# A two-layer hybrid network on one core: the experts phase written out chunk by chunk, the next chunk's normalisation and routing placed among this chunk's experts, and the weights loaded during attention

## What was changed

The weights get SBUF of their own for the time of attention and are loaded there. The hardware loops become straight code over the 16 chunks. Mean, variance, logits, turned weights and the begun sum of chunk g + 1 follow the second projection of experts 0, 1, 2, 4 and 5 of chunk g, with the matching pieces on ScalarE and VectorE; the next chunk's first two hidden projections follow its experts 6 and 7. `n`, `weight` and `acc` are doubled. The sum is begun in PSUM by a product of the tokens with the identity and one of the weights with the biases, in the banks of `stat` and `small`, and copied to `acc`. ScalarE's tables are loaded by explicit instructions. The core of the diff:

```diff
@@ -1140,6 +1140,7 @@
                 s.start(sp)
             sp.dma_start(w_h[:, :, 0:DM], w["W"].rearrange("(k p) n -> p k n", p=P)).then_inc(loaded, 16)
             sp.dma_start(a_cols[:, :], w["a"].rearrange("(c p) n -> p (c n)", p=P)).then_inc(loaded, 16)
+            load_ahead(sp)
             sp.wait_ge(loaded, 32)
+class ExpertWeights:
...
+    def __init__(self, nc, ctx):
+        sb = lambda name, shape: ctx.enter_context(nc.sbuf_tensor(name, shape, F32))
+        self.router = sb("router", [NE, DM])
+        self.w1 = sb("w1", [P, NE, KC, DM])
+        self.w2 = sb("w2", [P, NE, KC, DM])
+        self.b1 = sb("b1", [P, NE, KC])
+        self.b2 = sb("b2", [NE, DM])
+        self.loaded = ctx.enter_context(nc.semaphore("moe_loaded"))
+
+    def load(self, sp, w):
+        sp.dma_start(self.router[:, :], w["router_w"]).then_inc(self.loaded, 16)
+        sp.dma_start(self.b1[:, :, :], w["b1"].rearrange("e (k p) -> p e k", p=P)).then_inc(self.loaded, 16)
+        sp.dma_start(self.b2[:, :], w["b2"]).then_inc(self.loaded, 16)
+        sp.dma_start(self.w1[:, :, :, :], w["w1"].rearrange("e (k p) n -> p e k n", p=P)).then_inc(self.loaded, 16)
+        sp.dma_start(self.w2[:, :, :, :], w["w2"].rearrange("e (k p) n -> p e k n", p=P)).then_inc(self.loaded, 16)
+
+    ALL = 16 * 5
+
...
-            sp.dma_start(w1[:, :, :, :], w["w1"].rearrange("e (k p) n -> p e k n", p=P)).then_inc(loaded, 16)
-            with sp.Fori(0, CHUNKS) as g:
-                wait_apart(sp, acc_step, g, 2 + TILES * NE, passed)
-                sp.dma_start(rows[g], acc[:, :, :]).then_inc(stored.sem, 16)
+            for g in range(CHUNKS):
+                sp.wait_ge(acc_added.sem, acc_added.at(g, TILES * NE))
+                sp.dma_start(rows[g], acc[:, g % 2]).then_inc(stored.sem, 16)
...
-            with pe.Fori(0, CHUNKS) as g:
-                t = tokens(g)
-
-                wait(pe, rstd_step, g, 0)
...
+            def mean(g):
+                pe.wait_ge(acc_begun.sem, acc_begun.at(g, 0))
...
-                wait(pe, squared, g, 1)
+
+            def variance(g):
+                pe.wait_ge(squared.sem, squared.at(g, 1))
...
-                wait(pe, n_ready, g, 1)
-                wait(pe, weight_t_kept, g, 0)
+            def logits(g):
+                pe.wait_ge(n_ready.sem, n_ready.at(g, 1))
+                pe.wait_ge(acc_begun.sem, acc_begun.at(g, 0))
...
-                wait(pe, acc_step, g, 0)
-                wait(pe, x_held, g, 1)
+            def turn_weights(g):
+                pe.wait_ge(weight_ready.sem, weight_ready.at(g, 1))
...
+                last.then_inc(weight_turned.sem, 1)
+
+            def begin_acc(g):
+                pe.wait_ge(weight_t_kept.sem, weight_t_kept.at(g, 1))
+                pe.wait_ge(rstd_step.sem, rstd_step.at(g, 1))
+                pe.wait_ge(x_held.sem, x_held.at(g, 1))
                 for i in range(TILES):
                     for k in range(KC):
-                        last = nc.tensor.transpose(y_tile[i][:, k * P:(k + 1) * P], held[:, k, i * P:(i + 1) * P],
-                                                   ident[:, :])
-                last.then_inc(x_turned.sem, 1)
-
-                wait(pe, weight_ready, g, 1)
+                        nc.tensor.matmul(init_tile[i][:, k * P:(k + 1) * P], held[:, k, i * P:(i + 1) * P], ident[:, :],
+                                         start=(k == 0), stop=False, skip_group_check=True)
+                    last = nc.tensor.matmul(init_tile[i], weight_t[:, i * P:(i + 1) * P], ew.b2[:, :],
+                                            start=False, stop=True, skip_group_check=True)
+                last.then_inc(init_made.sem, 1)
+
+            def hidden(g, e):
+                pe.wait_ge(n_ready.sem, n_ready.at(g, 1))
+                pe.wait_ge(h_done.sem, h_done.at(g, KC * (e - 1)))
...
+                last.then_inc(h_made.sem, 1)
+
+            def answer(g, e):
+                pe.wait_ge(h_done.sem, h_done.at(g, KC * (e + 1)))
+                pe.wait_ge(acc_added.sem, acc_added.at(g, TILES * e))
...
+
+            FRONT = {0: mean, 1: variance, 2: logits, 4: turn_weights, 5: begin_acc}
+            mean(0)
+            variance(0)
+            logits(0)
+            hidden(0, 0)
+            turn_weights(0)
+            hidden(0, 1)
+            begin_acc(0)
+            for g in range(CHUNKS):
                 for e in range(NE):
-                    wait(pe, h_done, g, KC * (e + 1))
-                    wait(pe, acc_step, g, 2 + TILES * e)
+                        hidden(g, e + 2)
+                    elif g + 1 < CHUNKS:
+                        hidden(g + 1, e + 2 - NE)
...
-            with act.Fori(0, CHUNKS) as g:
+            def square(g):
+                act.wait_ge(centred.sem, centred.at(g, 1))
+                act.wait_ge(var_made.sem, var_made.at(g, 0))
+                nc.scalar.activation(sq[:, :, :], n[:, g % 2], ACT.Square).then_inc(squared.sem, 1)
+
+            def deviation(g):
+                nc.scalar.preload_act_table_set("natural_log_exp_and_others")
+                act.wait_ge(var_made.sem, var_made.at(g, 1))
+                act.wait_ge(n_ready.sem, n_ready.at(g, 0))
                 nc.scalar.activation(rstd[:, :], stat[:, 0:HALF], ACT.Ln, bias=eps5[:, 0:1]).then_inc(rstd_step.sem, 1)
-                wait(act, rstd_step, g, 1)
+                act.wait_ge(rstd_step.sem, rstd_step.at(g, 1))
                 nc.scalar.activation(rstd[:, :], rstd[:, :], ACT.Exp, scale=-0.5).then_inc(rstd_step.sem, 1)
-                wait(act, route_step, g, 7)
+
+            def exponential(g):
+                nc.scalar.preload_act_table_set("natural_log_exp_and_others")
+                act.wait_ge(route_step.sem, route_step.at(g, 7))
                 nc.scalar.activation(logit[:, :, :], logit[:, :, :], ACT.Exp).then_inc(top_exp.sem, 1)
+
+            def gelu_set():
+                nc.scalar.preload_act_table_set("gelu_and_others")
+
+            square(0)
+            deviation(0)
+            exponential(0)
+            gelu_set()
+            for g in range(CHUNKS):
                 for e in range(NE):
-                    wait(act, h_made, g, e + 1)
-
-                    wait(act, y_made, g, e - 1)
+                    act.wait_ge(h_made.sem, h_made.at(g, e + 1))
+                    act.wait_ge(y_made.sem, y_made.at(g, e - 1))
                     for m in range(KC):
                         nc.scalar.activation(hg[:, e % 2, m, :], h_bank[:, e % 2, m, 0:HALF], ACT.Gelu,
-                                             bias=b1[:, e, m:m + 1]).then_inc(h_done.sem, 1)
+                                             bias=ew.b1[:, e, m:m + 1]).then_inc(h_done.sem, 1)
+                    if g + 1 < CHUNKS:
+                        if e == 1:
+                            square(g + 1)
+                        if e == 2:
+                            deviation(g + 1)
+                            gelu_set()
+                        if e == 3:
+                            exponential(g + 1)
+                            gelu_set()
...
+            def centre(g):
+                dve.wait_ge(mean_made.sem, mean_made.at(g, 1))
+                dve.wait_ge(h_made.sem, h_made.at(g - 1, 0))
+                dve.wait_ge(x_held.sem, x_held.at(g - 1, 0))
...
+            def keep_weights(g):
+                dve.wait_ge(weight_turned.sem, weight_turned.at(g, 1))
+                dve.wait_ge(init_made.sem, init_made.at(g, 0))
                 nc.vector.tensor_copy(weight_t[:, :], small[0:NE, 0:HALF]).then_inc(weight_t_kept.sem, 1)
-                wait(dve, bias_made, g, 1)
-                wait(dve, acc_step, g, 1)
-                nc.vector.tensor_tensor(acc[:, :, :], acc[:, :, :], y_all, ALU.add).then_inc(acc_step.sem, 1)
-                wait(dve, weight_ready, g, 1)
+
+            def begin_acc(g):
+                dve.wait_ge(init_made.sem, init_made.at(g, 1))
+                dve.wait_ge(stored.sem, stored.at(g - 1, 0))
+                nc.vector.tensor_copy(acc[:, g % 2, 0:2], stat[:, :].rearrange("p (i n) -> p i n", i=2)
+                                      ).then_inc(acc_begun.sem, 1)
+                nc.vector.tensor_copy(acc[:, g % 2, 2], init_tile[2]).then_inc(acc_begun.sem, 1)
+
+            FRONT = {0: centre, 1: scale, 2: choose, 3: weigh, 4: keep_weights, 5: begin_acc}
+            for piece in range(6):
+                FRONT[piece](0)
+            for g in range(CHUNKS):
                 for e in range(NE):
-                    wait(dve, y_made, g, e + 1)
-                    wait(dve, acc_step, g, 2 + TILES * e)
+                    dve.wait_ge(y_made.sem, y_made.at(g, e + 1))
+                    if e == 0:
+                        dve.wait_ge(weight_ready.sem, weight_ready.at(g, 1))
+                        dve.wait_ge(acc_begun.sem, acc_begun.at(g, 2))
+                    else:
+                        dve.wait_ge(acc_added.sem, acc_added.at(g, TILES * e))
                     for i in range(TILES):
```

(156 more changed lines are left out.)

20 lines of the change are left out of this document (4 added, 16 removed).

## What the kernel has to compute

```python
t = t + _L1_attn_ref(_ln_t(t), L1_attn_W, L1_attn_a)
t = t + _L1_ffn_ref(_ln_t(t), router_w, w1, b1, w2, b2)

def _moe(tokens, router_w, w1, b1, w2, b2):          # in _L1_ffn_ref
    logits = tokens @ router_w.T
    probs = softmax(logits)
    rw, re = top_k(probs, 2)
    rw = rw / max(rw.sum(-1), 1e-12)
    combine = zeros((N, E)).at[arange(N)[:, None], re].set(rw)
    out = tokens
    for e in range(E):                                # E = 8
        h = gelu(tokens @ w1[e] + b1[e])
        out = out + combine[:, e:e + 1] * (h @ w2[e] + b2[e])
    return out
```

## The kernel as it stood

| what | value |
|---|---|
| time, median of 3 runs | 12574.06 us (12573.67 to 12576.66) |
| the profiled execution's own time / its span | 12577.9 us / 12575.8 us |
| busy share of the span: TensorE (PE), VectorE (DVE), ScalarE (ACT), GpSimd (POOL) | 91%, 88%, 67%, 77% |
| DMA traffic in slices 35 to 40 of 40, GB/s (a slice is 314.4 us) | 45, 0, 14, 6, 6, 8 |
| TensorE's granted clock in slices 35 to 40, tenths of full | 9, 7, 7, 9, 9, 9 |
| one chunk's front steps on TensorE: mean L1418, variance L1422, logits L1430 | 1.45, 1.56, 2.67 us |
| the same: tokens turned L1449, weights turned L1455, biases L1461 | 0.82, 0.49, 1.56 us |
| one expert's Gelu L1494 on ScalarE / sum L1574 on VectorE | 1.05 us / 1.27 us |

### Its profile

One profiled execution on the slowest core, in us unless ns is written; L12 is line 12 of the kernel. 1 busy time (PEld: TensorE's weight loads), 2 busy tenths in 40 slices (PEclk: granted clock), 3 DMA queues, 4 the chain that ended last, 5 costly groups with the idle time before them and its releaser, 6 DMA issues. The chain is left out here.

```text
span 12575.8 us, 147840 instructions
## 1 busy us (share of the span) xinstructions
PE 11416.9 (91%) x31638; PEld 5742.5 (46%) x31638; DVE 11105.0 (88%) x11556; ACT 8440.1 (67%) x16134; POOL 9696.2 (77%) x3157
## 2 busy tenths in 40 slices
PE   7999999999999999989999999999999999866888
PEld 3444444444444444444444444444444444444666
DVE  6999999999999999989999999999999999854222
ACT  6777777777777777767777777777777777611222
POOL 5888898898888889888888889988888899700000
PEclk9999999999999999999999999999999999977999
DMA  2111111111111111111111111111111111100000
GB/s 59 46 47 47 52 48 51 50 49 54 46 47 47 53 51 51 47 52 46 46 47 45 56 48 51 51 53 47 46 47 52 51 50 47 45 0 14 6 6 8
DMA packets 427557, 553.02 MB, mean 44 GB/s; under 512 B 87456, under 2 KB 407888, under 8 KB 426720
## 3 DMA queue, kind: packets, MB, share of 16 engines
q1 hardware_dynamic: 426720, 544.23, 14.6%
HBM read 493.68 MB, written 50.38 MB: 43 GB/s over the span
## 5 line engine op out<-in xcount | busy, mean ns | idle before, releaser
L569 POOL TENSOR_TENSOR dbx<-du,b_wide 128x1536 f32<-128x1536 f32 x2048 | 7041.0, 3450 | 843.3 <-DVE hs L1038 841.6
L1038 DVE TENSOR_TENSOR_SCAN hs<-a_bank,dbx 128x384 f32<-128x384 f32 (+1 forms) x7936 | 6960.2, 935 | 268.7 <-ACT a_bank L925 245.6
L925 ACT ACTIVATE a_bank<-delta,decay 128x384 f32<-128x384 f32 x7936 | 4487.2, 582 | 2326.6 <-DVE hs L1038 2288.0
L611 PE MATMUL y_bank<-hc,ident 128*128 128x512 f32 x12288 | 5629.4, 594 | 13.7 <-DVE hc L984 13.7
L984 DVE TENSOR_TENSOR hc<-hs,c_bank 128x1536 f32<-128x1536 f32 x1920 | 3317.0, 1728 | 117.2 <-PE c_bank L601 116.9
L611 PEld LDWEIGHTS y_bank<-hc,ident 128*128 128x128 f32 x12288 | 2294.3, 191 | 2337.8 <-issue 2265.1
L631 PE MATMUL prep_bank<-X,w_in 128*128 128x384 f32 x4144 | 1481.7, 490 | 28.2 <-DMA w_low<-in_L_conv_x_proj 14.8
L667 PE MATMUL prep_bank<-xin,tap_diag 128*128 128x384 f32 x3120 | 1132.3, 498 | 207.8 <-ACT prep_bank L816 190.3
L631 PEld LDWEIGHTS prep_bank<-X,w_in 128*128 128x128 f32 x4144 | 769.7, 190 | 753.5 <-issue 237.1
L667 PEld LDWEIGHTS prep_bank<-xin,tap_diag 128*128 128x128 f32 x3120 | 561.4, 190 | 869.0 <-ACT prep_bank L816 309.4
L525 POOL TENSOR_TENSOR tmp<-tmp,du 128x1536 f32<-128x1536 f32 x258 | 890.9, 3453 | 8.6 <-ACT du L852 6.9
(11 more groups left out here) (163 smaller groups left out, 10114.0 us busy)
## 6 DMA issues: line engine op xcount, KB each, us to landing
b_wide<-bc_scratch SPq DMA_DIRECT2D x2052, 192.0 KB, 2.9
c_wide<-bc_scratch SPq DMA_DIRECT2D x128, 192.0 KB, 3.7
fwd_scratch<-fo SPq DMA_DIRECT2D x64, 384.0 KB, 2.6
fwd_in<-fwd_scratch SPq DMA_DIRECT2D x64, 384.0 KB, 3.4
res_scratch<-fo SPq DMA_DIRECT2D x32, 384.0 KB, 2.9
res_in<-res_scratch SPq DMA_DIRECT2D x32, 384.0 KB, 3.9
w_in<-in_L_conv_in_proj SPq DMA_DIRECT2D x9, 1024.0 KB, 5.7
bc_scratch<-low SPq DMA_DIRECT2D x129, 48.0 KB, 2.6
```

Of the source, the lines that this page charges most:

```text
L569: nc.gpsimd.tensor_tensor(dbx_buffer(cur, s)[:, :, 1:], du[:, cur.half], wide(b_wide[:, s % SLOTS, :]), ALU.mult).then_inc(dbx_ready.sem, 1)
L611: last = nc.tensor.matmul(y_bank[:, c:c + 512], ident[:, :], flat[:, c:c + 512], start=False, stop=(s == DS - 1), skip_group_check=True)
L925: return nc.scalar.activation(decay_bank(n)[:, 1:1 + HALF], delta[:, ch.half, c, :], ACT.Exp, scale=decay[:, ch.back, c, s:s + 1])
L1038: nc.vector.tensor_tensor_scan(hs[:, s % 2, c, first:], decay_bank(n)[:, first:1 + HALF], dbx_buffer(cur, s)[:, c, first:], 0.0, ALU.mult, ...
```

## Forecast, written ahead of the run

TensorE was taken to set the pace in the experts phase: before 16 x 61.97 + 30.5 = 1022 us, after 20.6 + 16 x 41.4 + 15 x 7.3 = 793 us. That is 229 us less: 12345 us, range 12320 to 12385.

## Measured

Run time went down by 1.5%.

The changed kernel takes 12386.99 us, median of four runs (12385.74 to 12388.69), against 12573.97 us for the kernel before: a ratio of 0.9851 (95% interval 0.9834 to 0.9868), or 187 us less. The prediction was 12345 us, 12320 to 12385.

A forecast was written before the change was run, and what follows sets the result against it.

The forecast's parts named there:

- One expert starts every 5.17 us: Experts phase, inside a chunk: TensorE sets the pace, two projection groups fill each 5.17 us, eight experts take 41.4 us.
- Only its TensorE work stays on the path: Normalisation, routing and start of the sum, 20.6 us a chunk: moved between experts, only 9.4 us of TensorE work remain.
- the waits should be met: Front steps among experts: ScalarE and VectorE, busy 15.7 and 18.0 of 62 us, finish each piece within one expert's time.
- The router's products at half the time: Router product in each chunk's front steps: 2.67 us before, should halve at TensorE's full clock.
- I estimate 7.3 us: TensorE's front work per chunk: 9.4 us by the table, lowered to 7.3 us by router product and sharing between neighbours.
- the share with a neighbour: Front work on TensorE: each group of products should share about 0.15 us with the group next to it.
- The 30.5 us vanish: Ahead of all chunks: TensorE's 30.5 us wait for the weights goes entirely, since attention lasts far longer than the transfer.
- The first chain and the last chunk: Ends of the experts phase: 20.6 us for the first chain, still unhidden, and 41.4 us for a chunk's eight experts.
- The way to a slower end: Experts phase: full clock not held over 800 us without pauses, 793 growing to about 1430 us, 12980 us total; slower 0.02.
- the sum with 9.4 us a chunk: Whole kernel, with front work at the table's 9.4 us a chunk instead of 7.3: 12376 us.

## Looking back

### Why the predicted gain was right in kind and too large in size

The main cause of the gain is where the front steps stand, that is normalisation, routing and the begin of the sum. Before, those of each chunk of 384 tokens ran between the experts of two chunks, with TensorE waiting on ScalarE and VectorE; a chunk took 61.97 us, of which eight experts need 41.4. Now they run among the experts of the chunk before. With the order alone put back the kernel took 12517.96 us instead of 12386.99, so by the medians the placement is worth 131 us of 187, and by the traces of the phase 122: some 84 us of waits and 38 us of TensorE's busy time at a higher clock. By the traces the phase's length splits in this way:

| what | us of the experts phase and its first wait | from |
|---|---|---|
| the front steps among the experts | 122 | the order put back: 940.8 against 818.4 us |
| all other parts together (tables, doubled tiles, sum begun in PSUM) | 52 | the kernel before against the order put back: 992.6 and 940.8 us |
| of these, ScalarE's function tables loaded by explicit instructions | 29 | put into the kernel before alone: 992.6 and 963.4 us |
| the weights loaded during attention | 17.5 | TensorE's wait at the head of the phase: 30.5 and 13.0 us |

The rows sum to 192 us, the difference of the two profiled spans; the medians differ by 187. Of the 23 us or so that the tables leave of the 52, 18.3 are TensorE's wait for VectorE's copies into the sum, 1.1 us a chunk: with the tables alone it stayed, with the order put back it was gone. The sum begun in PSUM is the likely reason, but no run changed this alone, so it is argued and not shown. Writing out the loops is worth nothing (ratio 0.9997).

Point by point:

- "One expert starts every 5.17 us", and TensorE sets the pace: held. The second and first projections take the same 2.75 and 2.74 us after the change.
- "Only its TensorE work stays on the path", "the waits should be met": held. TensorE is busy for all of a chunk, 49.42 of 49.42 us, and its waits in ScalarE's and VectorE's chain come in the first chunk only.
- The router's products at half the time: held, 1.40 us instead of 2.67.
- "I estimate 7.3 us" of front work on TensorE in a chunk: this term failed. It is 49.4 - 41.4 = 8.1 us, and 9.7 us in the six chunks where the clock falls. The piece that was mis-sized is the begun sum, the products of the tokens with the identity and of the weights with the biases: doubled transposes and biases, 1.64 + 1.56 us less the share with a neighbour, about 3.05 us, against 3.69 measured. Its bias products use eight rows and alternate with products of 128 rows; at three changes in each chunk the weight load stood 0.33 us, and in the six chunks the next eight products behind the sum took 4.54 us instead of 2.85, the granted clock being 0.58. With the bias product filled up with zeros to 128 rows, same columns and order, the sum took 2.64 us, the clock fell behind none of the sums, a chunk took 48.25 us (front work 6.9 us) and the kernel 12357.53 us, 12 us above the forecast instead of 42.
- "The 30.5 us vanish": failed as well. 13.0 us of them remain, since VectorE is still finishing attention for nearly that long after TensorE's last product there. Before, the transfer was issued only after this, at 11566.0 us where VectorE had ended at 11564.1, so only its 17.5 us could go. With the weights loaded at the head again the first wait was 31.0 us, 18 us longer.
- The first chain and the last chunk came to 818.4 - (9 x 49.42 + 6 x 51.10) = 67 us where 62 stood in the sum; in the first chain the mean, the router's and the next products ran at about the half clock (2.90, 2.73 and 5.45 us, where later chunks have 1.45, 1.40 and 2.83).
- The way to a slower end, a clock that does not last 800 us without pauses: did not happen. From 11610 us on the clock is 0.99, 0.97 and 1.00 in three long stretches. Its warning had a grain of truth, as it fell without any pause. (The price named for it, about 1430 us, is rough: 793 us at 5.00 to 2.74 would be 1447. Nothing hangs on it.)

The misses add up: 13.0 for the wait, and 818.4 - 793 = 25 for the phase, 38 of the 42 us; the other 4 are the gap between the profiled spans (192 us apart) and the medians (187). The range ended 2 us too low: its end lay 9 us above the sum with 9.4 us a chunk, and the 13.0 us of the wait had no place in it.

### What to carry to other kernels

Before a wait is counted as gain, look at what else ends while it lasts: here 30.5 us put down to a transfer were 13 us of another engine's tail and then 17.5 us of the transfer. Steps between two chunks can be hidden among the work of the chunk before, and the rest of such a change should still be run apart, since here one table load a chunk inside the chain was worth 28 us. Where small products with few rows are put among full ones, try the rows filled with zeros, which brought 29.5 us here, and look at the weight loads' idle time and at the clock behind them.

### What the hardware showed unexpectedly

- A change of rows costs time in the weight load: between the products of eight and of 128 rows it stood 0.33 us, three times in a chunk, and with 128 rows throughout the sum not at all. The Trainium skill, "TensorE: Matmul & The Clock Gate", section "Part 2: What happens when you issue a matmul", says that weight loads are pulled ahead of running products where the row groups don't conflict or a background buffer takes them. The traces show the pull-ahead where all products have 128 rows (a load at 12052.87 us for products that start at 12053.08) and its absence at the change (load and products both start at 12026.28); which of the two conditions fails there, no run here shows.
- The granted clock fell from 2.4 to 1.2 GHz with TensorE busy without a pause: 1.00 in the 3.9 us of the begun sum, 0.58 in the 4.1 us behind it, and 0.50 from 12030 to 12032 us. It fell behind the begun sum of six neighbouring chunks, and of the first, and not behind the others, whose work is the same; with the bias product on 128 rows it fell behind none. The same page, in "Part 1: The HAM clock gate (the "warmup" mystery)", has the clock gated by how busy the array was; here busy time in the profile was no guard against it.
- The same pause doesn't always meet the same clock. Ahead of the router's products TensorE waited 3.5 us a chunk in the kernel before, and they took 2.17 to 2.73 us. With the wait at 2.2 us they took 1.50 to 1.76 us in 14 of 16 chunks where the front steps were put back in turn, but 2.73 in nine of 16 where only the explicit table loads were put into the kernel before. Where they ran at 1.50 us, the fall came in the next eight products (4.52 us).
